# A gated delta rule stage: 16x16 diagonal blocks inverted by back substitution on VectorE, three doublings instead of seven, and the sequences written out as a pipeline

### What does this kernel compute?

```python
def _gated_delta_rule(q, k, v, g, beta):
    qT = jnp.moveaxis(q, 1, 0)
    kT = jnp.moveaxis(k, 1, 0)
    vT = jnp.moveaxis(v, 1, 0)
    gT = jnp.moveaxis(g, 1, 0)
    bT = jnp.moveaxis(beta, 1, 0)
    S0 = jnp.zeros((q.shape[0], H, Kd, Vd), q.dtype)

    def step(S, inp):
        q_t, k_t, v_t, g_t, b_t = inp
        S = S * jnp.exp(g_t)[..., None, None]
        kv = jnp.einsum('bhk,bhkv->bhv', k_t, S)
        delta = (v_t - kv) * b_t[..., None]
        S = S + k_t[..., :, None] * delta[..., None, :]
        o = jnp.einsum('bhk,bhkv->bhv', q_t, S)
        return (S, o)
    _, o = jax.lax.scan(step, S0, (qT, kT, vT, gT, bT))
    return jnp.moveaxis(o, 0, 1)
...
def _forward(x, ln1_g, ln1_b, ln2_g, ln2_b, rms_in_w, Wq, Wk, Wv, conv_q_w, conv_k_w, conv_v_w, Wa, dt_bias, A_log, Wb, Wg, o_norm_w, Wo, W2, b2):
    b, t, _ = x.shape
    h = _layernorm(x, ln1_g, ln1_b)
    h = _rmsnorm(h, rms_in_w)
    q = _causal_conv_silu(h @ Wq, conv_q_w).reshape(b, t, H, Kd)
    k = _causal_conv_silu(h @ Wk, conv_k_w).reshape(b, t, H, Kd)
    v = _causal_conv_silu(h @ Wv, conv_v_w).reshape(b, t, H, Vd)
    q = _l2norm(q) * Kd ** (-0.5)
    k = _l2norm(k)
    g = -jnp.exp(A_log) * jax.nn.softplus(h @ Wa + dt_bias)
    beta = jax.nn.sigmoid(h @ Wb)
    o = _gated_delta_rule(q, k, v, g, beta)
    gate = (h @ Wg).reshape(b, t, H, Vd)
    o = _rmsnorm(o, o_norm_w) * jax.nn.silu(gate)
    enc = o.reshape(b, t, VAL_DIM) @ Wo
    x = x + enc
    h2 = _layernorm(x, ln2_g, ln2_b)
    x_out = jax.nn.gelu(h2 @ W2 + b2, approximate=False) + x
    return x_out
```

### Which lines change?

The first four levels of the doubling go. The matrices of all heads and chunks of a sequence are stored to DRAM by rows of 128 numbers and loaded back so that each of the 64 diagonal blocks of 16x16 lies on one partition. VectorE inverts them by back substitution, 15 rows with one multiplication and one reduction each, and writes the transpose by one copy. Both are stored to DRAM block by block, in runs of 16 numbers, into areas that were filled with zeros at the start of the stage, and whole rows are loaded from there as the start of the three doublings left. The loop is written out: every engine works on sequence b's doublings, on the substitution of sequence b + 1, on the decay terms and products of sequence b + 2 and on the state and output of sequence b - 1. The copies into small tiles at the head of the loop's body are gone; the matmuls read the large tiles at fixed addresses.

```diff
--- before.py
+++ after.py
...
+    FIRST, BS, AHEAD = 4, 16, 2
+    NL = LEVELS - FIRST
...
@@ -1266,11 +1268,24 @@
...
-    gam, nt, pt, xm, xt, ym = (st.sb(n, [P, 2, H, P]) for n in ("gam", "nt", "pt", "xm", "xt", "ym"))
+    gam, xm, ym = (st.sb(n, [P, 2, H, P]) for n in ("gam", "xm", "ym"))
+    xt = st.sb("xt", [P, 2, 2, H, P])
+    pt = st.sb("pt", [P, 4, 2, H, P])
+    quads = lambda ap: ap.rearrange("p (b u h n) -> p b u h n", b=2, u=2, h=H)
+    nts = [quads(K.ln_xc), quads(K.ln_sq)]
+    nt = lambda b: nts[(b % 4) // 2][:, b % 2]
+    x16 = [quads(x[:, :, :].rearrange("p s n -> p (s n)")[:, 0:TOK]) for x in xi]
+    BLOCKS = 2 * H * P // BS
+    ub = st.sb("ub", [BLOCKS, 2, BS, BS])
+    w16 = st.sb("w16", [BLOCKS, 2, BS, BS])
+    tmp = st.sb("tmp", [BLOCKS, BS, BS])
+    stride = P // BS * (BS * P + BS)
+    dram_u = nc.dram_tensor("delta_u", (2, 2 * H * stride), F32, kind="Internal").ap()
+    dram_x = nc.dram_tensor("delta_x", (4, 2 * H * stride), F32, kind="Internal").ap()
+    full = lambda ap: ap.rearrange("(h n) -> h n", n=stride)[:, 0:P * P].rearrange("h (r c) -> r h c", c=P)
+    blocks = lambda ap: ap.rearrange("(q n) -> q n", n=BS * P + BS)[:, 0:BS * P].rearrange("q (s c) -> q s c", c=P)[:, :, 0:BS]
+    x_loaded = [st.x0_loaded, st.x1_loaded]
...
+            sp.wait_ge(st.zeroed, 1)
+            for i in range(4):
+                sp.dma_start(full(dram_x[i, :]), gam[:, :, :, :].rearrange("p u h n -> p (u h) n")).then_inc(st.z_stored, 16)
+
+            def to_blocks(b):
+                sp.wait_ge(st.nt_done, 2 * b + 2)
+                if b >= 2:
+                    sp.wait_ge(st.u_loaded, 16 * (b - 1))
+                sp.dma_start(full(dram_u[b % 2, :]), nt(b).rearrange("p u h n -> p (u h) n")).then_inc(st.u_stored, 16)
+                sp.wait_ge(st.u_stored, 16 * (b + 1))
+                if b >= 2:
+                    sp.wait_ge(st.w_done, b - 1)
+                sp.dma_start(ub[:, b % 2], blocks(dram_u[b % 2, :])).then_inc(st.u_loaded, 16)
+
+            def from_blocks(b):
+                sp.wait_ge(st.w_done, b + 1)
+                if b == 0:
+                    sp.wait_ge(st.z_stored, 64)
+                if b >= 2:
+                    sp.wait_ge(x_loaded[b % 2], 32 * (b // 2))
+                    sp.wait_ge(st.xt_new, 2 * NL * (b - 2) + 2)
+                    sp.wait_ge(st.x_new, 2 * (NL - 1) * (b - 2) + 2)
+                for i in range(2):
+                    sp.dma_start(blocks(dram_x[2 * (b % 2) + i, :]), w16[:, i]).then_inc(st.w_stored, 16)
+                sp.wait_ge(st.w_stored, 32 * (b + 1))
+                for i in range(2):
+                    sp.dma_start(x16[i][:, b % 2].rearrange("p u h n -> p (u h) n"), full(dram_x[2 * (b % 2) + i, :]))\
+                        .then_inc(x_loaded[b % 2], 16)
+
+            to_blocks(0)
+            from_blocks(0)
+            to_blocks(1)
+            for b in range(1, SEQS):
+                from_blocks(b)
+                if b + 1 < SEQS:
+                    to_blocks(b + 1)
...
-            with pe.Fori(0, SEQS) as b:
+
+            def decay_sums(b):
...
+
+            def products(b):
+                pe.wait_ge(st.gam_exp, 2 * b + 2)
...
-                for lv in range(LEVELS):
-                    for u in range(2):
-                        pe.wait_ge(st.bm_done, b * (2 * LEVELS) + (2 * lv + u + 1))
-                        if lv == 0:
-                            pe.wait_ge(st.gam_exp, b * 2 + (u + 1))
-                        else:
-                            pe.wait_ge(st.x_new, b * (2 * LEVELS - 2) + (2 * (lv - 1) + u + 1))
-                        for i in range(H):
...
-                    if lv == 0:
-                        continue
-                    for u in range(2):
-                        pe.wait_ge(st.y_copied, b * (2 * LEVELS - 2) + (2 * (lv - 1) + u + 1))
-                        pe.wait_ge(st.xt_new, b * (2 * LEVELS) + (2 * (lv - 1) + u + 1))
...
+            def first_product(b, lv, u):
+                n = NL * b + lv - FIRST
+                pe.wait_ge(st.bm_done, 2 * n + u + 1)
+                if lv == FIRST:
+                    pe.wait_ge(x_loaded[b % 2], 32 * (b // 2 + 1))
+                    if b:
+                        pe.wait_ge(st.xt_new, 2 * (n - 1) + u + 1)
+                else:
+                    pe.wait_ge(st.x_new, 2 * ((NL - 1) * b + lv - FIRST - 1) + u + 1)
+                x = x16[1][:, b % 2, u] if lv == FIRST else xm[:, u]
                 for i in range(H):
-                    mm = nc.tensor.matmul(K.ps[:, 6, i * VD:(i + 1) * VD], xt[:, 0, i, :],
-                                          v_tm[:, bass.ds(b * 2, 1), i * VD:(i + 1) * VD].rearrange("p a v -> p (a v)"),
+                    mm = nc.tensor.matmul(K.ps[:, 2 * u, toks(i, P)], bm[:, n % 2, u, i, :], x[:, i, :], start=True, stop=True)
+                mm.then_inc(st.y_ready, 1)
...
+            def second_product(b, lv, u):
+                n = NL * b + lv - FIRST
+                pe.wait_ge(st.y_copied, 2 * n + u + 1)
+                x = x16[0][:, b % 2, u] if lv == FIRST else xt[:, b % 2, u]
+                if lv > FIRST:
+                    pe.wait_ge(st.xt_new, 2 * (n - 1) + u + 1)
+                for i in range(H):
+                    mm = nc.tensor.matmul(K.ps[:, 2 * u, toks(i, P)], ym[:, u, i, :], x[:, i, :], start=True, stop=True)
+                mm.then_inc(st.xt_ready, 1)
+                if lv < LEVELS - 1:
+                    for i in range(H):
+                        mm = nc.tensor.matmul(K.ps[:, 2 * u + 1, toks(i, P)], x[:, i, :], ym[:, u, i, :], start=True, stop=True)
+                    mm.then_inc(st.xx_ready, 1)
...
+            def delta_first(b):
+                pe.wait_ge(st.xt_new, 2 * NL * (b + 1))
+                pe.wait_ge(st.pt_done, 2 * min(b + AHEAD + 2, SEQS))
...
+            for b in range(AHEAD):
+                decay_sums(b)
+                products(b)
+            for b in range(SEQS + 1):
+                now, ahead, last = b < SEQS, b + AHEAD < SEQS, b >= 1
+                if now:
+                    first_product(b, 4, 0)
+                if ahead:
+                    decay_sums(b + AHEAD)
+                if now:
+                    first_product(b, 4, 1)
+                    second_product(b, 4, 0)
+                    second_product(b, 4, 1)
+                if ahead:
+                    products(b + AHEAD)
+                if now:
+                    first_product(b, 5, 0)
+                    first_product(b, 5, 1)
+                if last:
+                    delta_first(b - 1)
+                if now:
+                    second_product(b, 5, 0)
+                    second_product(b, 5, 1)
+                if last:
+                    state_and_out(b - 1)
+                if now:
+                    first_product(b, 6, 0)
+                if last:
+                    seen_state(b - 1)
+                if now:
+                    first_product(b, 6, 1)
+                    second_product(b, 6, 0)
+                if last:
+                    delta_second(b - 1)
+                if now:
+                    second_product(b, 6, 1)
+                if last:
+                    out_second(b - 1)
...
+            act.wait_ge(st.z_stored, 64)
+            for b in range(AHEAD):
+                decay(b)
+            for b in range(SEQS + 1):
+                now, ahead, last = b < SEQS, b + AHEAD < SEQS, b >= 1
+                if now:
+                    copy_y(b, 4, 0)
+                if ahead:
+                    decay(b + AHEAD)
+                if now:
+                    copy_y(b, 4, 1)
+                    copy_y(b, 5, 0)
+                    copy_y(b, 5, 1)
+                if last:
+                    copy_delta(b - 1, 0)
+                    copy_out(b - 1, 0)
+                if now:
+                    copy_y(b, 6, 0)
+                    copy_y(b, 6, 1)
+                if last:
+                    copy_delta(b - 1, 1)
+                    copy_out(b - 1, 1)
...
+            nc.gpsimd.memset(gam[:, :, :, :], 0.0).then_inc(st.zeroed, 1)
             pool.wait_ge(st.c_ready, 16)
-            with pool.Fori(0, SEQS) as b:
+            pool.wait_ge(st.conved, 4)
+            for i in range(2):
+                p = nc.gpsimd.memset(xi[i][:, :, :], 0.0)
+            pool.wait_ge(st.g_done, 1)
...
+            for b in range(AHEAD):
+                decay_terms(b)
+                causal(b)
+            level(0, 4)
+            for b in range(SEQS):
+                level(b, 5)
+                if b + AHEAD < SEQS:
+                    decay_terms(b + AHEAD)
+                    causal(b + AHEAD)
+                level(b, 6)
+                if b + 1 < SEQS:
+                    level(b + 1, 4)
...
+            nc.vector.memset(w16[:, :, :, :], 0.0).then_inc(st.ones, 1)
+            dve.wait_ge(st.ones, 1)
+            for i in range(BS):
+                v = nc.vector.memset(w16[:, 0, i, i:i + 1], 1.0)
+            v.then_inc(st.ones, 1)
```

(128 more changed lines are left out.)

132 lines of the change are left out of this document (48 added, 84 removed).

### What did one profiled run look like?

One profiled execution on the slowest core, in us unless ns is written; L12 is line 12 of the kernel. 1 busy time (PEld: TensorE's weight loads), 2 busy tenths in 40 slices (PEclk: granted clock), 3 DMA queues, 4 the chain that ended last, 5 costly groups with the idle time before them and its releaser, 6 DMA issues. The chain is left out here.

```text
span 3120.7 us, 45083 instructions
## 1 busy us (share of the span) xinstructions
PE 2539.1 (81%) x15874; PEld 1762.2 (56%) x15874; DVE 1900.6 (61%) x4018; ACT 1508.2 (48%) x3740; POOL 822.2 (26%) x598
## 2 busy tenths in 40 slices
PE   7999997979887979884888888671777987899987
PEld 4555554645644646533777875330423764778967
DVE  5666667948747949656434434337566997474644
ACT  4444445847635737644122223552655764255751
POOL 0000003616404606400434341000002973025400
PEclk9999998999999989986999999895987998687986
DMA  1000002100002100000000000000001221000010
GB/s 39 10 10 10 10 7 69 25 21 22 18 5 72 29 14 22 18 19 0 1 0 0 0 0 0 10 10 3 6 10 41 89 75 70 10 1 1 1 57 15
DMA packets 24925, 63.97 MB, mean 20 GB/s; under 512 B 3216, under 2 KB 9872, under 8 KB 23728
## 3 DMA queue, kind: packets, MB, share of 16 engines
q1 hardware_dynamic: 24752, 61.75, 6.6%
HBM read 44.84 MB, written 1.18 MB: 15 GB/s over the span
## 5 line engine op out<-in xcount | busy, mean ns | idle before, releaser
L797 ACT ACTIVATE window_s<-window_s,window_soft 128x128 f32<-128x128 f32 x512 | 199.0, 396 | 5.2 <-DVE window_soft L960 5.2
L875 POOL TENSOR_TENSOR window_pa<-window_pa,window_pb 128x1024 f32<-128x1024 f32 x64 | 151.4, 2366 | 153.3 <-DVE window_pb L942 153.3
L867 POOL TENSOR_TENSOR window_s<-window_s,window_soft 128x512 f32<-128x512 f32 x128 | 132.9, 1039 | 219.6 <-DVE window_soft L897 219.6
L1523 ACT ACTIVATE delta_ym<-ps 128x512 f32<-128x512 f32 x96 | 57.4, 598 | 262.1 <-PE ps L1380 262.1
L960 DVE CUSTOM_DVE_ANT_0 window_s<-ps,window_mask,window_nrn 128x128 f32<-128x128 f32 x512 | 148.5, 346 | 47.1 <-PE ps L642 30.2
L1691 DVE TENSOR_TENSOR delta_xt<-delta_xt,ps 128x512 f32<-128x512 f32 x96 | 66.1, 688 | 165.8 <-PE ps L1396 145.8
L605 PE MATMUL ps<-window_wa,window_sh 128*128 128x512 f32 x256 | 133.5, 647 | 41.1 <-DVE window_pb L942 28.3
L2631 DVE TENSOR_TENSOR_SCAN mamba_bx<-ps,mamba_ab 128x256 f32<-128x256 f32 x256 | 154.6, 668 | 19.1 <-PE ps L2417 18.7
L1579 POOL TENSOR_TENSOR delta_bm<-delta_nt,delta_ct 128x512 f32<-128x512 f32 x112 | 147.0, 1332 | 68.0 <-PE ps L1380 67.4
L858 POOL MEMSET window_sh<- 64x2048 f32 x2 | 3.6, 1800 | 570.0 <-POOLq L52 570.0
L95 ACT ACTIVATE ln_sq<-ln_xc 128x512 f32<-128x512 f32 x120 | 75.1, 632 | 134.1 <-DVE ln_xc L110 134.1
(11 more groups left out here) (572 smaller groups left out, 6914.1 us busy)
## 6 DMA issues: line engine op xcount, KB each, us to landing
mamba_cbr<-mamba_c SPq DMA_DIRECT2D x32, 512.0 KB, 3.7
window_vs<-window_vt SPq DMA_DIRECT2D x64, 128.0 KB, 2.3
switch_w<-in_switch_w SPq DMA_DIRECT2D x4, 2048.0 KB, 10.1
window_wa<-in_window_wa SPq DMA_DIRECT2D x4, 1152.0 KB, 6.9
linattn_wb<-in_linattn_wb SPq DMA_DIRECT2D x6, 513.0 KB, 3.6
window_wb<-in_window_wb SPq DMA_DIRECT2D x4, 537.5 KB, 7.8
window_sh<-y SPq DMA_DIRECT2D x16, 128.0 KB, 2.2
window_sh<-y SPq DMA_DIRECT2D x16, 127.5 KB, 2.4
```

What stands on the lines that cost most here:

```text
L797: a = nc.scalar.activation(s[:, k % 2, e, c, :], s[:, k % 2, e, c, :], ACT.Exp, scale=-1.0, bias=soft[:, k % 2, e, 1, c:c + 1], accum_out= ...
L867: nc.gpsimd.tensor_tensor(s[:, k % 2, e], s[:, k % 2, e], soft[:, k % 2, e, 3, :].unsqueeze(2).to_broadcast([P, QC, P]), ALU.mult)\
L875: nc.gpsimd.tensor_tensor(own, own, pb[:, :, :, :].rearrange("p a h d -> p (a h d)"), ALU.add)\
```

### How fast was the old version?

| what | us |
|---|---|
| median of 3 runs (3120.94 to 3125.17) | 3124.53 |
| the profiled execution's own time | 3122.68 |
| its span | 3120.7 |
| TensorE matmul busy | 2539.1 (81%) |
| VectorE busy | 1900.6 (61%) |
| ScalarE busy | 1508.2 (48%) |
| GpSimd busy | 822.2 (26%) |

### Faster or slower?

The edit saved 5.1% of the run time.

| | median us | runs | against the kernel before |
|---|---|---|---|
| before | 3124.85 | 3120.94 to 3127.03 (4) | |
| changed | 2966.25 | 2960.46 to 2968.96 (4) | 0.9491, 95% interval 0.9473 to 0.9509 |

The changed kernel is 5.1% faster, 158.6 us. Its profiled execution has a span of 2958.7 us, 162.0 less than before. The loop accounts for nearly all of that: ScalarE takes up the first output of the finished loop at 1913.1 us before and at 1756.1 us after (the squares `ln_xc<-delta_o_f`), 157.0 us earlier. The other 5.0 us lie in the stages behind it, which took 1207.6 us before and 1202.6 after.

A forecast was written before the change was run, and what follows sets the result against it. The prediction took a ring of transfers (24 us) and VectorE work, 38 to 40 us, as the limit. Start 25 us, seven rings of 40 and 37 at the end made 342 against 446: 3020 us, between 2965 and 3095.

The forecast's parts named there:

- The loop is bound by latency: Doubling loop before the change: seven levels follow each other through the engines, and VectorE waits 20.8 us for matmuls.
- The estimate for the levels that go: Doubling loop: four of the seven levels go, about 5.5 us each.
- 64 products at 276 ns: TensorE in the changed loop: matmuls left, with some 8 us of others 26 us a sequence.
- The new period is a ring of transfers and substitution of 40 us: Changed loop: substitution, stores, loads and the next substitution set the time per sequence, 38 to 40 us.
- The transfers: DMA between substitutions: 8 us for 1.5 MB, 10 for the short stores, 6 for the short load, 24 together.
- VectorE's part: VectorE between transfers: 7.5 us for 30 small operations, 0.4 for the transpose, 5.5 for subtractions and masked products.
- The start: Changed loop before its seven periods: 25 us.
- the end: Changed loop after its seven periods: transfers, three levels and the last state, 37 us.
- The transfers set the period, TensorE lies below: Changed loop: substitution and transfers bind at 38 to 40 us; TensorE's 26 us a sequence stays below.
- the ring: Changed loop: chain from one substitution through stores and loads to the next, 38 to 40 us.
- Transfers three times as slow end slower: 64-byte runs at three times the allowance: transfers 56 us, period 70, kernel near 3230 us; slower had chance 0.08.

### Why was the prediction right in direction and short in size?

The prediction said 3020 us, 104 us less, in a range of 2965 to 3095; measured were 2966.25 us, 158.6 less, 1.3 us inside the range's lower edge. The direction and the kind of limit were foreseen, and the gain was half as large again as forecast. That it fell into the range at all is luck: of the four executions of the changed kernel the fastest took 2960.46 us and the slowest 2968.96.

**The main cause** of the gain is that the change does two things of which each needs the other. With the written-out pipeline alone and all seven levels the kernel took 3068.89 us, 0.9802 of the kernel before as it ran beside it (62 us less); with the blocks and three levels alone, one sequence after another, it took 3170.75 us, 1.0135 of it (42 us more). Together they give 0.9491 (159 us less). Cutting the levels takes away TensorE's work, which else fills the pipeline (40.7 of 44.1 us in each period of the run with seven levels); the pipeline hides transfers and substitution, which else are waited for (period 60.5 us). Together the period is 30.5 us, and it was 54.6.

**"The loop is bound by latency": partly wrong.** The prediction took VectorE's 20.8 us of waiting in each sequence for latency of the chain. A level came every 6.1 us before, and TensorE worked for 5.6 of them, six groups of four products that start about 0.9 us apart. Most of the idle time that VectorE showed was TensorE's work, seen from the other side. From the timeline of TensorE in the kernel before, one level:

```profile
1603.02 1.16 PE L1380 MATMUL ps<-delta_xm,delta_bm 128*128 128x128 f32 x8 [0.48 <-DVE delta_xm L1695]
1604.01 1.06 PE L1391 MATMUL ps<-delta_xt,delta_ym 128*128 128x128 f32 x8
1604.90 1.06 PE L1396 MATMUL ps<-delta_ym,delta_xt 128*128 128x128 f32 x8
1605.80 1.06 PE L1391 MATMUL ps<-delta_xt,delta_ym 128*128 128x128 f32 x8
1606.69 1.06 PE L1396 MATMUL ps<-delta_ym,delta_xt 128*128 128x128 f32 x8
1607.59 1.06 PE L1380 MATMUL ps<-delta_xm,delta_bm 128*128 128x128 f32 x8
1609.12 1.16 PE L1380 MATMUL ps<-delta_xm,delta_bm 128*128 128x128 f32 x8 [0.48 <-DVE delta_xm L1695]
```

Over a whole sequence TensorE was idle for 9 of 54 us, and this is why the overlap alone was worth only 62 us. The estimate for the levels that go, 5.5 us each, did little harm, being near 6.1. Four products leave eight records that overlap, so "64 products at 276 ns", which took the time of one record for that of one product, isn't a right reading of the rows; its sum of 26 us of matmuls a sequence still came near the 25.2 that TensorE worked in each period.

**"The new period is a ring of transfers and substitution of 40 us": the term that failed.** The transfers were put at 24 us and took 13.9. The two stores in 64-byte runs took 3.3 us where 10 were allowed, the load in such runs 2.8 where 6 were, while the 1.5 MB of rows took 7.8 where 8 were. VectorE's part was put at 13.4 us and took 17.0: a substitution that nothing disturbs takes 8.7 us for its rows (measured with one sequence at a time) where 7.5 were allowed, and in the pipeline operations stretched by GpSimd come on top (waits for TensorE were 0.25 us of it in this period and 2.75 in the one before). The terms, 24 and 13.4, add up to 37.4, and 2.6 more were put in without a term of their own. So the transfers were 10.1 us too long and the round-up 2.6, and VectorE's part was 3.6 too short, which makes 30.9 us, as this period measured. The mean period was 30.5 us and not 40, so seven took 213.5 us and not 280. The start was 30 us where 25 were forecast, the end 38 where 37 were. From 1475 us to the loop's end it was 281 us where 342 were forecast, and the kernel before needed 438 there, not the 446 of the prediction. The forecast gain of 104 us, with 61 of the former added and 8 of the latter taken off, is the 157 us by which the loop ended earlier.

**"The transfers set the period, TensorE lies below": half right.** With them shorter than assumed, the turns that TensorE and VectorE pass to each other limit as much. With about 9.5 us of transfers taken out of the ring by another order of the same stores and loads, the period fell from 30.5 to 30.1 us; with 12.8 us more in it, it grew to 40.9. With the doubling's products put ahead of the delta product on TensorE it was 30.0, and with both orders changed 28.8 (2956.07 us). VectorE's rows lie on both paths: without them the period fell to 22.7 us and the kernel to 2916.48 us, where TensorE was full. So shorter transfers alone would bring nearly nothing in the changed kernel as it is, and longer ones would cost all that they grow beyond some 2 us. TensorE's wait of 4.6 us, which stands in five of the periods, costs more than itself: right after it the granted clock was 0.50 for about 4 us, and a period's matmuls took 25.2 us where they took 22.5 in the run without the rows, at 1.00. What is left of the wait after both changes of order was only read from the trace, and no run tried to take it away.

**"Transfers three times as slow end slower": not tested at that size.** They took 13.9 us and not 24, let alone 56. With 12.8 us more of them in each period the kernel took 3046.26 us, still below the kernel before.

### What carries over to other kernels?

Two halves of a change that free different resources can't be priced one by one: here one half was worth 62 us, the other cost 42, and together they gained 159. Before calling a stage latency-bound, look at the engine that the idle one waits for; if it works 5.6 of every 6.1 us, an overlap has little to win until its work is cut. In a pipeline over iterations list every ring that returns to its start, the hand-overs between engines in program order as well as the transfers, since the second one can be close behind the first (here 0.4 us a period).

### What did the runs show of the hardware?

Operations of VectorE with two inputs in SBUF took up to 1.3 us instead of 0.15 to 0.5 while GpSimd worked. The first fence is VectorE's timeline in the changed kernel, the second GpSimd's of the same moment:

```profile
1642.38 0.16 DVE L1855 TENSOR_TENSOR delta_tmp<-delta_w,delta_ub 64x4 f32<-64x4 f32 x1
1642.57 0.15 DVE L1859 TENSOR_REDUCE delta_w<-delta_tmp 64x2 f32<-64x4 f32 x1
1642.75 1.01 DVE L1855 TENSOR_TENSOR delta_tmp<-delta_w,delta_ub 64x9 f32<-64x9 f32 x1
1643.80 0.15 DVE L1859 TENSOR_REDUCE delta_w<-delta_tmp 64x3 f32<-64x9 f32 x1
1643.99 1.01 DVE L1855 TENSOR_TENSOR delta_tmp<-delta_w,delta_ub 64x16 f32<-64x16 f32 x1
```

```profile
1642.47 2.50 POOL L1716 TENSOR_TENSOR delta_gam<-delta_gam,delta_ct 128x512 f32<-128x512 f32 x2 [3.25 <-ACT delta_gam L1628]
```

The 64x9 product took 0.16 us with GpSimd idle, in the run with one sequence at a time, and 1.01 here. The GpSimd row holds two operations of about 1.25 us; the first stretched product ends with the first of them and the second with the second. The reductions with one input never took more than 0.38 us, and the subtractions with one input in PSUM stayed at 0.69. The Trainium skill, page "SBUF — State Buffer", section "SBUF: two separate sides", says that an operation of VectorE with two inputs in SBUF and one of GpSimd that reads SBUF exclude each other on a shared pair of ports for the whole instruction; the rows agree, the stretched products and the untouched reductions both. Not every operation with a single input is safe, though: the copy of the blocks, SBUF to SBUF, took 0.37 us in the changed kernel and up to 1.37 in the run without the rows, where it met GpSimd's work.

A store or load of 64 KB in 1,024 runs of 64 bytes landed in 2.6 to 2.7 us, where 64 KB in the kernel before took 1.9. The Trainium skill, page "DMA: Bandwidth & Descriptors", section "Specifications", says that below 512 bytes a transfer loses line rate by a read-modify-write; the trace doesn't show the read-modify-write itself. The two kinds of 64 KB differ by 0.7 to 0.8 us in all, and as they differ in partitions too, no run says how much of it is due to the short runs. The same 512 KB store took 3.2 us alone and 6.1 us behind two row loads.

TensorE's granted clock followed its work. It was 1.00, the upper level (2.4 GHz), in stretches where TensorE worked 22.5 of 23 or 36.3 of 39 us; the mean was 0.89 in the changed kernel's period, where it worked 25 of 31, and 0.74 where it worked 28.6 of 60. In the changed kernel it stood at 0.50, the lower level (1.2 GHz), from 1656.2 to 1660 us, right after the idle time of 4.62 us, and at 1.00 from 1661 on, after TensorE had worked without a break from 1656.2. In that stretch the group of eight matmul records that else takes 1.06 us took 2.02. With one sequence at a time, after 26 us of idle time, the first sixteen records took 3.76 us; at 1.00 sixteen take 2.05.
